# Chunked scan: loops of eight steps instead of two on four engines, and two small copies moved directly behind v

### What is the reference?

```python
def step(S, inp):
    qi, ki, vi, ei = inp
    kh = jnp.einsum('bchd,bhde->bche', ki, S)
    target = vi - ki
    mu = jnp.mean(kh, -1, keepdims=True)
    rstd = jax.lax.rsqrt(jnp.var(kh, -1, keepdims=True) + EPS)
    kh_hat = (kh - mu) * rstd
    g = w * kh_hat + b - target
    gw = g * w
    v_new = (gw - jnp.mean(gw, -1, keepdims=True) - kh_hat * jnp.mean(gw * kh_hat, -1, keepdims=True)) * rstd
    A = jnp.einsum('bchd,bshd->bhcs', qi, ki)
    A = jnp.where(tri, A, 0.0) * jnp.transpose(ei, (0, 2, 1))[:, :, None, :]
    qh = jnp.einsum('bchd,bhde->bche', qi, S) - jnp.einsum('bhcs,bshe->bche', A, v_new)
    o = qi + _ln(qh, w, b)
    S = S - jnp.einsum('bchd,bche->bhde', ki * ei[..., None], v_new)
    return (S, o)
```

### Which lines change?

On GpSimd, ScalarE, TensorE and VectorE, the loop body now has eight steps instead of two. Steps 1 (VectorE: 2) to 7 stand ahead of the loop, the loop has six turns instead of 30, and the last steps, from 56 on, stand behind it; their step numbers are constants. On VectorE, the two operations that fill `sums` and `base` for step i+1 are moved from the start of step i+1 to behind v of step i, ahead of the transposes.

```diff
-    B = 2 * C
+    B, U = 2 * C, 8
...
             cut(0, 0)
-            body(1, 1)
-            with pool.Fori(1, NC // 2 - 1) as n:
-                body(n * 2, 0)
-                body(n * 2 + 1, 1)
+            for m in range(1, U):
+                body(m, m % 2)
+            with pool.Fori(1, NC // U - 1) as n:
+                for t in range(U):
+                    body(n * U + t, t % 2)
+            for m in range(NC - U, NC - 2):
+                body(m, m % 2)
...
-            with act.Fori(1, NC // 2 - 1) as n:
-                body(n * 2, 0)
-                body(n * 2 + 1, 1)
-            body(NC - 2, 0)
-            body(NC - 1, 1, False)
+            for i in range(1, U):
+                body(i, i % 2)
+            with act.Fori(1, NC // U - 1) as n:
+                for t in range(U):
+                    body(n * U + t, t % 2)
+            for i in range(NC - U, NC):
+                body(i, i % 2, i < NC - 1)
...
-            body(1, 1)
-            prepare(2, 0)
-            with_state(1, 1)
-            with pe.Fori(1, NC // 2 - 1) as n:
-                for u in range(2):
-                    body(n * 2 + u, u)
-                    prepare(n * 2 + (u + 1), 1 - u)
-                    with_state(n * 2 + u, u)
-            body(NC - 2, 0)
-            prepare(NC - 1, 1, False)
-            with_state(NC - 2, 0)
+            def whole(i, u, next_k=True):
+                body(i, u)
+                prepare(i + 1, 1 - u, next_k)
+                with_state(i, u)
+
+            for i in range(1, U):
+                whole(i, i % 2)
+            with pe.Fori(1, NC // U - 1) as n:
+                for t in range(U):
+                    whole(n * U + t, t % 2)
+            for i in range(NC - U, NC - 1):
+                whole(i, i % 2, i < NC - 2)
...
+            def take(i):
+
+                dve.tensor_copy(sums[:, :, 3], eta[:, bass.ds(i, 1), :].rearrange("p a f -> p (a f)")).then_inc(step, 1)
+                dve.tensor_scalar(base[:, :, 1], chunk(r, i), -1.0, None, ALU.mult).then_inc(step, 1)
+
...
-                dve.tensor_copy(sums[:, :, 3], eta_i).then_inc(step, 1)
-                dve.tensor_scalar(base[:, :, 1], r_i, -1.0, None, ALU.mult).then_inc(step, 1)
                 dve.wait_ge(kh_ps, i + 1)
...
                 dve.tensor_tensor(halves(v[:, u]), scaled[:, :, 0], scaled[:, :, 1], ALU.add).then_inc(v_ready, 1)
                 if more:
+                    take(i + 1)
                     turn_k(i + 1, 1 - u)
 
+            take(0)
             turn_k(0, 0)
             body(0, 0)
             body(1, 1)
             dve.wait_ge(r_rest, 16 * HH)
-            with dve.Fori(1, NC // 2 - 1) as n:
-                body(n * 2, 0)
-                body(n * 2 + 1, 1)
-            body(NC - 2, 0)
-            body(NC - 1, 1, False)
+            for i in range(2, U):
+                body(i, i % 2)
+            with dve.Fori(1, NC // U - 1) as n:
+                for t in range(U):
+                    body(n * U + t, t % 2)
+            for i in range(NC - U, NC):
+                body(i, i % 2, i < NC - 1)
```

### Where does the old version spend its time?

How to read it: one execution, slowest core, us unless ns; L and a number is a source line. 1 busy time by engine, 2 the same in 40 slices (tenths; PEclk the granted TensorE clock), 3 DMA queues, 4 the chain that set the end, 5 groups by cost and what they waited for, 6 DMA issues and landing times. The chain is left out here.

```text
span 840.8 us, 25713 instructions
## 1 busy us (share of the span) xinstructions
PE 618.6 (74%) x8376; PEld 468.6 (56%) x8377; DVE 444.6 (53%) x1935; ACT 227.7 (27%) x830; POOL 386.9 (46%) x549
## 2 busy tenths in 40 slices
PE   4886999999943982246666666614888999999970
PEld 4664777777732541245555555513756777777750
DVE  4651233222218339279999999987573222222326
ACT  1421333333311541012222222213331333333320
POOL 4265777777520006122222222263056777777730
PEclk8897999999985995555555555555799999999995
DMA  7994222233116111621010000120101322223207
GB/s 261 366 354 124 87 86 92 83 90 66 20 55 235 50 64 35 64 55 25 25 25 25 9 20 21 26 51 0 51 1 29 101 81 84 91 87 85 41 1 249
DMA packets 55431, 69.69 MB, mean 83 GB/s; under 512 B 26294, under 2 KB 47510, under 8 KB 54304
## 3 DMA queue, kind: packets, MB, share of 16 engines
q1 hardware_dynamic: 39216, 37.55, 14.9%
q0 software_dynamic: 12096, 24.95, 10.8%
q10 hardware_dynamic: 4080, 6.69, 2.3%
HBM read 52.35 MB, written 24.90 MB: 92 GB/s over the span
## 5 line engine op out<-in xcount | busy, mean ns | idle before, releaser
L704 PE MATMUL bank<-w_gu,work 128*128 x504 | 188.1, 496 | 2.7 <-ACT work L666 2.5
L1266 PE MATMUL bank<-work 32*32 32x16 f32 x6112 | 120.8, 227 | 83.9 <-issue 30.5
L1266 PEld LDWEIGHTS bank<-work 32*32 32x32 f32 x6112 | 110.5, 152 | 94.1 <-issue 94.1
L626 POOL DMA_INDIRECT res_d<-work,put x126 | 127.2, 1009 | 59.4 <-DVE work L656 39.3
L620 POOL DMA_INDIRECT work<-xln_d,take x126 | 122.5, 972 | 45.4 <-issue 34.8
L649 DVE TENSOR_TENSOR work<-work,bank 128x192 f32<-128x192 f32 x126 | 44.7, 355 | 175.3 <-ACT work L675 175.3
L704 PEld LDWEIGHTS bank<-w_gu,work 128*128 128x128 f32 x504 | 95.0, 193 | 48.0 <-issue 9.4
L675 ACT ACTIVATE work<-bank 128x192 f32<-128x192 f32 x126 | 41.6, 330 | 221.0 <-PE bank L704 221.0
L656 DVE COPY work<-bank 128x256 f32<-128x256 f32 x126 | 53.5, 425 | 75.3 <-PE bank L726 75.3
L1174 POOL TENSOR_TENSOR work<-work,own_head 128x64 f32<-128x64 f32 x64 | 20.6, 323 | 155.1 <-DVE work L1362 141.8
L724 PE MATMUL bank<-w_d,work 128*128 x252 | 75.7, 382 | 0.7 <-DVE work L656 0.7
(11 more groups left out here) (213 smaller groups left out, 964.6 us busy)
## 6 DMA issues: line engine op xcount, KB each, us to landing
w_gu<-w_gu_in SPq DMA_DIRECT2D x3, 3456.0 KB, 25.0
work<-res_d SPq DMA_DIRECT2D x16, 512.0 KB, 6.3
w_d<-w_d_in SPq DMA_DIRECT2D x3, 1152.0 KB, 29.0
xln_d<-work SPq DMA_DIRECT2D x16, 128.0 KB, 1.8
work<-xln_d,take POOLq DMA_INDIRECT x126
res_d<-work,put POOLq DMA_INDIRECT x126, 2.4
w_gu<-w_gu_in ACTq DMA_DIRECT2D x1, 1920.0 KB, 11.7
w_d<-w_d_in SPq DMA_DIRECT2D x3, 576.0 KB, 31.6
```

The costliest lines, as they stand in the source:

```text
L626: pool.indirect_dma_start(S["res_d"], bass.IndirectOffsetOnAxis(ap=S["put"][:, s:s + 1], axis=0), y[:, s % RING, :], None, bounds_check=la ...
L704: mm = pe.matmul(ps_gu[u % 2][:, 0:2 * I], xt[:, u % 2, f * P:(f + 1) * P], S["w_gu"][:, bass.ds(e, 1), f * 2 * I:(f + 1) * 2 * I], start= ...
L1266: mm = pe.matmul(out[q, f], lhs[q, f], rhs[q, f], start=start and f == 0, stop=stop and f == 1, skip_group_check=True, tile_position=(b, b))
```

### What were the times without the change?

| | |
|---|---|
| time of three runs | 842.47 us median (838.58 to 847.48) |
| the profiled execution's own time | 842.6 us |
| its span in the trace | 840.8 us |
| granted TensorE clock, mean | 0.785 of full speed |
| TensorE matmul busy, whole span | 618.6 us (74%) |
| VectorE busy, whole span | 444.6 us (53%) |
| GpSimd busy, whole span | 386.9 us (46%) |
| ScalarE busy, whole span | 227.7 us (27%) |
| first and last v of the scan start at | 352.5 us and 547.2 us |

### What was predicted before the run?

The prediction took one serial chain through VectorE to bound the scan. GpSimd's shift was to save 60 x 0.06 = 3.6 us, about 3 us with six turns left, giving 839 us, range 829 to 846.

### What happened to the run time?

Slower: a run takes 2.0% more time than it did.

The kernel after takes 858.41 us (median of four runs, 855.98 to 861.34), the kernel before 842.08 us beside it. The ratio is 1.0197, with a 95% interval of 1.016 to 1.0234: slower by about 2%, or 16.3 us.

A forecast was written before the change was run, and what follows sets the result against it.

The forecast's parts named there:

- What bounds the scan: Scan of 64 chunks: one serial chain through VectorE (v, TensorE batch, x, thirteen small operations, next v), 3.09 us a chunk.
- Slower would need stalls in the long straight code of TensorE, of which the last chunks show none: TensorE's unrolled code in the scan: instruction stalls as the way to a slowdown; over 1% slower given chance 0.05.
- The loop turns taken away: Scan loop: 24 of 30 turns removed, each holding up x by 0.19 us; 4.6 us at most, largely won back.
- The moved copies shift GpSimd and may spare 0.06 us a chunk: Behind v: transposes and GpSimd come about 0.2 us later, disturbing VectorE less behind x; 60 x 0.06 = 3.6 us.
- The sum, about 3 us faster: Whole scan: 3.6 us from GpSimd's shift, about 3 us with the six turns left; within 1% given chance 0.75.

### Why was the prediction wrong?

The forecast was 839 us, within 829 to 846; the kernel took 858.41 us. The main cause is that TensorE's loop of eight steps holds too many instructions to be run again at every turn from what the engine still holds. At two of its five turns TensorE stood for about 7 us without instructions (4.88 and 2.34 us at the first), and v came 9.69 and 9.34 us behind the v before it instead of about 2.9 us: 13.2 us together. The eight steps behind each standstill, in which the code was fetched again, took 3.23 and 3.17 us on average, against 2.90 us in the seven after the first eight: about 4.7 us more. The instruction queue had 36 fetches of 16 KB in the scan where the kernel before had 4. With TensorE's loop alone put back to two steps the kernel took 839.39 us; with nothing but TensorE's loop set to eight steps in the kernel before it took 856.87 us against 841.57 us. So TensorE's loop accounts for 19.0 us of the kernel after, and alone it costs 15.3 us; the measured loss is 16.3 us.

**What bounds the scan: right, until instructions run out.** The prediction had one serial chain of v, a short TensorE batch, x, thirteen small operations and the next v. The chain held in every trace. It also says why the standstill falls on the time in full: nothing else in the scan can go on while TensorE has no instructions.

**"Slower would need stalls in the long straight code of TensorE, of which the last chunks show none": the step that failed.** It put stalls for instructions at nothing in its sum, looked for the danger in the wrong place and gave it a chance of 0.05. Straight code cost little in the kernel after too: ahead of and behind the loop no step from the fifth on is over 3.6 us. The danger was in the loop's jump back: a loop of two steps holds 384 recorded matmuls and weight loads, one of eight 1,536, and the last steps of the kernel before, which hold no jump, could say nothing of that. A loop of six steps on TensorE had no standstill (840.56 us), and neither had a loop of eight steps with half of its matmuls left out (longest step 3.05 us instead of 9.67 us). The amount of code in the loop was the cause, not the number of steps or of turns.

**The loop turns taken away: 4.6 us at most, and largely won back behind x: right, though the mean did not show it.** In the kernel before v to v is 3.04 us across a turn and 3.00 us within a pair: of the 0.19 us by which a turn holds up x, 0.04 us is left, about 1 us for 24 turns. The prediction read this from the mean of 3.09 us a chunk, but that mean contains one step of 7.73 us, a wait for the load of r. The runs can't resolve so little. With the copies moved and loops of two the kernel took 842.80 us; with the other three engines' loops of eight added, TensorE's left at two, it took 839.39 us, 3.4 us less between medians, which is not clear of the scatter, as single runs of each spread over more than 5 us. In the profiled executions of these two the turns had become fewer but each dearer: with the loops of eight v to v was 3.31 us at most of the turns. The average of 56 steps was the same, 2.99 us with loops of two and 2.98 us with loops of eight.

**The moved copies shift GpSimd and may spare 0.06 us a chunk: the shift happened, the gain was mis-sized.** The shift was 0.30 us instead of about 0.2 us: GpSimd starts 0.20 us behind x instead of 0.10 us ahead. The gain measured is 0.035 us a chunk (3.021 to 2.986 us), 2.0 us in 56 steps, and the time with the copies moved alone, 842.80 us, shows none of it (ratio 1.0014, interval 0.9989 to 1.0039). The cause is visible in the timeline: two VectorE operations behind x still meet GpSimd's and take 0.30 and 0.35 us, where they take 0.19 and 0.18 us at the scan's end with GpSimd idle. Which of the two engines is held up can make 0.17 us of difference in a step, as the last section shows for one pair of steps.

**The sum, about 3 us faster.** For the change without TensorE's part it holds: 839.39 against 841.57 us, 2.2 us faster (ratio 0.9979, interval 0.9960 to 0.9998). That the sum agrees is partly luck: the term that made it up, 60 x 0.06 = 3.6 us from the moved copies, did not show in the time of the kernel with the copies moved alone. The error of the forecast lies in the term that was left out, TensorE's standstills.

### What carries over to other kernels?

Before a loop is unrolled further, count the instructions between its start and its jump on each engine, above all on TensorE, where one batch is dozens of them; what VectorE, ScalarE and GpSimd bore here without harm cost TensorE 15 to 19 us. An "issue" wait of several microseconds right at a loop's turn, with fetches on the instruction queue in the same stretch, is its mark. And a chain that is serial through several engines gains little from fewer turns: at most the part of a turn that stands on the chain. Here x came 0.19 us late at a turn, and from v to v 0.04 us of that was left.

### What did the runs show of the hardware that was not expected?

The eight-step loop stood still at every second turn only. In the kernel after, the turns at about 424 and 479 us cost 6.8 and 6.4 us (9.69 and 9.34 less 2.9); at the turns between, v to v was 3.3 to 3.5 us. The fetches follow the same pattern. Counted from the v ahead of each pass to the v at its end, within 345 to 570 us, they were:

| TensorE's loop | ahead of the loop | pass by pass | behind it |
|---|---|---|---|
| of eight (the kernel after) | 5 | 6, 1, 8, 1, 8, 0 | 7 |
| of eight alone (the rest as before) | 6 | 6, 1, 8, 1, 8, 1 | 6 |
| of six, the other three of eight | 4 | 5, 0, 1, 0, 0, 0, 0, 0 | 7 |

The loop of six steps was fetched once. That of eight was fetched in every second pass, and the passes between ran almost without a fetch. Why one pass could be run again from what was held and the next could not was not settled.

Part of the unequal length of steps comes from how the operations of two engines meet. In the kernel after with TensorE's loop put back to two steps, these are GpSimd's and VectorE's in two steps in a row (start us, us):

```profile
430.16 0.32 POOL L1174 TENSOR_TENSOR work<-work,own_head 128x64 f32<-128x64 f32 x1 [1.92 <-DVE work L1371]
430.23 0.29 DVE L1387 TENSOR_TENSOR work<-work 128x32 f32<-128x32 f32 x1
430.43 0.37 POOL L1178 TENSOR_TENSOR work<-work,own_head 128x64 f32<-128x64 f32 x1
430.44 0.18 DVE L1388 TENSOR_TENSOR work<-work 128x32 f32<-128x32 f32 x1
...
433.00 0.32 POOL L1174 TENSOR_TENSOR work<-work,own_head 128x64 f32<-128x64 f32 x1 [1.92 <-DVE work L1371]
433.07 0.29 DVE L1387 TENSOR_TENSOR work<-work 128x32 f32<-128x32 f32 x1
433.27 0.32 POOL L1178 TENSOR_TENSOR work<-work,own_head 128x64 f32<-128x64 f32 x1
433.29 0.35 DVE L1388 TENSOR_TENSOR work<-work 128x32 f32<-128x32 f32 x1
```

The starts are the same within 0.02 us, relative to the first line of each step. In the first, VectorE's second product takes 0.18 us and GpSimd's 0.37 us, and the step 2.84 us from v to v; in the second VectorE's takes 0.35 us and GpSimd's 0.32 us, and the step takes 3.14 us. One of the two is held up, not both. This makes 0.17 us of the 0.30 us between the steps; the other 0.13 us falls later on VectorE, between L1402 and L1405, whose starts are 0.24 us apart instead of 0.11 us, and its cause was not sought. The Trainium skill (SBUF — State Buffer, section "Who interferes with whom") says that VectorE and GpSimd share a pair of SBUF ports under an exclusive lock. The trace agrees in that one engine's operation grows while the other's stays short: by 0.17 us on VectorE, or by 0.05 us on GpSimd.
